# Another order of steps in a four-block attention and mixture-of-experts kernel on eight cores

## The chip, the cores and the metric

The kernel runs on one Trainium2 chip, as one program on all 8 of its cores (cores 0 to 3 are one die, 4 to 7 the other). The cores don't talk to each other. The metric is the device time of the slowest core in microseconds (us); smaller is better.

## What is computed

Four blocks follow each other, on x of 4 batches x 512 positions x 256 features:

```python
x = x + tanh(g_xattn[0]) * xattn0(layernorm(x), ctx, ctx, ...)   # 16 heads, relative positions, causal
x = x + tanh(g_ffn[0])   * ffn0(layernorm(x), Wr, Wi, Wo)        # 8 experts, top 2, two linear maps
x = x + tanh(g_xattn[1]) * xattn1(layernorm(x), ctx, ctx, mask)  # 16 heads, masked keys
x = x + tanh(g_ffn[1])   * block(layernorm(x), ...)              # attention over the 4 batches, then 8 experts, top 2, gelu
```

In the first block the scores are q.k plus a shifted q.position term. In the second the two maps of each expert have nothing between them, so the kernel multiplies them into one 256x256 matrix per expert ("fold"). In the fourth, the attention runs over the batch axis (length 4, causal), and each expert is a 256 to 512 map, gelu, and a 512 to 256 map.

## The kernel before

**Tiling.** Each core takes every eighth query position: 64 positions of each batch, 256 rows in all, which are two tiles of 128 rows (tile 0 is batches 0 and 1, tile 1 batches 2 and 3). Keys and values are computed for all 512 positions on every core. Attention work comes in *units*: a unit is a pair of heads of one batch, 128 rows (64 queries x 2 heads) by 512 keys. A batch has 8 units (SLOTS), a *group* is 4 of them (PAIRS), a layer has 32, so units 0 to 31 are the first cross-attention and 32 to 63 the second.

**One list of steps.** `schedule()` (L81) writes one list by hand, and every engine goes through this list and does its own part of each step, in order, so the place of a step in the list is its place in the queue of TensorE (PE), VectorE (DVE), ScalarE (ACT), GpSimd (POOL) and SyncE (SP, the DMA queue) alike. Each engine waits on semaphores for what it needs; a wait holds all that stands behind it on that engine.

**A unit** (`attend()`, L186). For unit u: `scores` (PE products L713 for a whole group at once; DVE L1247 adds shift or mask and finds the least), `exponentials` (ACT L1035), `turn_p` (PE transposes L790, copied out of the bank by ACT or DVE, L923) two units later in the first layer and three in the second (lags), and per group `inverse` (DVE), `weigh` (PE L805 and L809, probabilities times values) and `gather` (DVE L1263 to L1266, which empties the bank of `weigh` into `attended`). In r = u mod 4, r = 0 and r = 1 each carry two `scores` on DVE. `weigh` stands at the end of a unit; `gather` stands near the front of the next one, behind that unit's two `scores`.

**Banks.** PSUM banks are used in rings (L230): "project" has two banks (0 and 7) for keys, values, folds, mixes, `weigh`, `turn_x`, `route` and the like; "scores" has four; "turned" has two (5 and 6). A product into "project" needs the bank that was filled two such steps earlier to be drained.

**Around the units.** `fillers` spread keys, values and the eight folds over the units of each batch. `beside` puts the work on x between them: `first_block(t)` (project_out, norm, route, gates, four mixes, norm, new queries) from units 20 and 36 on (FIRST_BLOCK, FIRST_BLOCK_AT), and `second_block(0)` from unit 54 on (BESIDE, FIRST_TILE). A "norm" of `beside` stands behind `gather` at the front of its unit, all other steps of `beside` at the unit's end. Units 64 to 69 are the tail of the loop, where only turn_p, weigh and gather are left.

**Relative positions.** `relative` products are copied to SBUF (`keep_relative` L926), written to DRAM and read back shifted (SP L587 and L603, `skewed`); the fold's results lie where the relative tiles were, so the first fold waits for all those writes (L1285).

**Experts.** After the loop `expert_steps()` (L148) gives, for each tile, `hidden` (PE L873, gelu on ACT L1061) and `experts` (PE L890, DVE L1368). In the second tile weights and hidden values are split into two parts (`parts_h`, `split`). `second_block(1)` runs between them (SECOND_TILE).

**The opening** loads inputs, holds PE busy with 13 + 4 products that nobody reads (WARM_UPS, MORE_WARM_UPS), normalizes x, makes queries, positions (L730), and the first keys and values.

## Time and profile before

| | us |
|---|---|
| median of 2 runs | 299.51 (295.07 and 303.95) |
| the profiled execution, its own time | 294.58 |
| span of its slowest core (core 1) | 292.8 |
| spans of the 8 cores | 281.7 to 292.8 |

| engine, core 1 | busy us | share |
|---|---|---|
| PE | 251.6 | 86% |
| DVE | 177.5 | 61% |
| ACT | 154.9 | 53% |
| POOL | 24.0 | 8% |

The profile shows one execution. Its page gives the slowest core; every view can be asked for each core. Busy time says how much an engine does; the idle time ahead of an instruction, and what ended it, says what the engine waited for. The granted clock is 1.00 where TensorE ran at 2.4 GHz and 0.50 where it ran at 1.2 GHz.

### The profile page before, as it was taken

The page shows a single profiled execution, that of the slowest core. Times are in us where ns is not written, and L with a number is a line of the kernel's source. Part 1 is how long each engine was busy: PE and PEld are TensorE (multiplying, and loading weights), DVE is VectorE, ACT ScalarE, POOL GpSimd, SP SyncE. Part 2 cuts the span into 40 slices and gives each one's busy share as a digit, 9 for nine tenths or more (in the row PEclk, how much of TensorE's full clock was granted, in tenths as well). Part 3 has the DMA queues.
Part 4 walks back from the last instruction along what each step waited for, and adds up shares of the span by engine and source line. Part 5 has one row for each costly group of instructions (what it writes and reads, how often), then busy time and mean ns, then how long its engine had stood idle before and what let it go on. Part 6 is the DMA issues. An engine that isn't in the chain of part 4 may idle for free.

```text
span 292.8 us, 6019 instructions; the slowest of 8 cores (281.7 to 292.8 us)
## 1 busy us (share of the span) xinstructions
PE 251.6 (86%) x2194; PEld 205.5 (70%) x2194; DVE 177.5 (61%) x473; ACT 154.9 (53%) x325; POOL 24.0 (8%) x39
## 2 busy tenths in 40 slices
PE   8768799999958697969876796996976999998995
PEld 7525668878746476848764675884645979998995
DVE  1383747777526729375768265888674649627843
ACT  1626637877536443528854232887751317439731
POOL 1650023020000100010010001002001200000000
PEclk9979959999999999977999597999797799999999
DMA  6994899999999824000051009709800000000000
GB/s 154 297 232 104 224 251 263 261 186 254 274 286 270 219 56 144 2 0 2 2 192 37 0 1 296 279 6 286 286 4 0 2 1 2 0 0 2 18 2 18
DMA packets 28684, 35.98 MB, mean 123 GB/s; under 512 B 2800, under 2 KB 20848, under 8 KB 28528
## 3 DMA queue, kind: packets, MB, share of 16 engines
q1 hardware_dynamic: 27920, 34.81, 42.9%
q10 hardware_dynamic: 736, 0.79, 1.0%
q8 instruction: 18, 0.29, 0.4%
q14 instruction: 10, 0.08, 0.1%
HBM read 27.01 MB, written 8.59 MB: 122 GB/s over the span
## 4 chain that ended last, share of the span: by engine, by line
PE 58%; DVE 16%; DMA 8%; issue 7%; SPq 5%; ACT 4%; ACTq 1%; POOL 1%; DVEq 0%
PE bank L873 9%; PE bank L890 8%; PE bank L762 6%; PE bank L775 6%; PE bank L790 6%; DMA scr_rel<-rel 5%; PE bank L713 5%; PE bank L841 3%; PE bank L783 3%; DMA biases<-in_const 3%; DVE probs L1247 2%; PE bank L805 2%; PE bank L849 2%; PE bank L730 2%; PE bank L819 2%
## 5 line engine op out<-in xcount | busy, mean ns | idle before, releaser
L1035 ACT ACTIVATE probs<-probs,small 128x512 f32<-128x512 f32 x64 | 45.9, 718 | 7.6 <-DVE small L1247 7.6
L790 PE MATMUL bank<-const,probs 128*128 128x128 f32 x256 | 40.3, 285 | 3.4 <-ACT turned_p L923 3.0
L790 PEld LDWEIGHTS bank<-const,probs 128*128 128x128 f32 x256 | 30.4, 145 | 13.5 <-issue 5.6
L923 ACT ACTIVATE turned_p<-bank 128x352 f32<-128x352 f32 (+1 forms) x58 | 30.0, 519 | 16.2 <-PE bank L790 16.1
L873 PEld LDWEIGHTS bank<-xT,w 128*128 128x128 f32 x256 | 31.3, 198 | 1.0 <-issue 0.6
L873 PE MATMUL bank<-xT,w 128*128 128x128 f32 x256 | 31.9, 281 | 0.0
L1247 DVE CUSTOM_DVE_ANT_0 probs<-bank,skew 128x512 f32<-128x512 f32 x32 | 20.8, 687 | 8.4 <-PE bank L713 4.0
L775 PE MATMUL bank<-wv_high,ctx_high 128*128 128x256 f32 x64 | 19.8, 310 | 5.8 <-DVE attended L1266 5.8
L1061 ACT ACTIVATE hiddenT<-bank 128x512 f32<-128x512 f32 x16 | 9.5, 597 | 26.8 <-PE bank L873 26.8
L1247 DVE CUSTOM_DVE_ANT_0 probs<-bank,mask_f 128x512 f32<-128x512 f32 x32 | 20.5, 687 | 1.9 <-PE bank L713 1.8
L783 PE MATMUL bank<-wo,wi 128*128 128x256 f32 x64 | 15.4, 385 | 5.5 <-DVE attended L1266 3.1
L713 PE MATMUL bank<-keys,query 32*128 32x512 f32 x192 | 17.4, 445 | 2.0 <-ACT rel L933 2.0
L775 PE MATMUL bank<-wv_high,ctx_low 128*128 128x256 f32 x64 | 18.6, 291 | 0.0
L775 PE MATMUL bank<-wv_low,ctx_high 128*128 128x256 f32 x64 | 18.6, 291 | 0.0
L663 POOL TENSOR_SCALAR small<-small 128x1 f32<-128x1 f32 (+1 forms) x11 | 2.4, 218 | 194.0 <-DVE small L1141 194.0
L775 PEld LDWEIGHTS bank<-wv_high,ctx_high 128*128 128x128 f32 x64 | 12.7, 198 | 7.4 <-DVE attended L1266 6.7
L783 PEld LDWEIGHTS bank<-wo,wi 128*128 128x128 f32 x64 | 11.7, 190 | 7.9 <-issue 6.5
L762 PE MATMUL bank<-ctx_high,wk_high 128*128 128x512 f32 x32 | 15.7, 491 | 1.6 <-DVE attended L1266 1.6
L805 PE MATMUL bank<-turned_p,values 128*32 128x128 f32 (+2 forms) x512 | 16.7, 275 | 0.0
L805 PEld LDWEIGHTS bank<-turned_p,values 128*32 128x32 f32 x512 | 13.3, 116 | 3.5 <-issue 3.3
L1299 DVE SCALAR_TENSOR_TENSOR x<-bank,small,x 128x256 f32<-128x256 f32 x16 | 7.7, 483 | 12.6 <-PE bank L841 12.4
L890 PE MATMUL bank<-w,hiddenT 128*128 128x256 f32 x64 | 15.1, 379 | 0.0
(149 smaller groups left out, 522.4 us busy)
## 6 DMA issues: line engine op xcount, KB each, us to landing
w<-in_w SPq DMA_DIRECT2D x16, 512.0 KB, 8.6
scr_rel<-rel SPq DMA_DIRECT2D x16, 256.0 KB, 4.2
...
```

Of the source, the lines that this page charges most:

```text
L713: mm = pe.matmul(psum(unit_step)[:, :], left[quarter(p), half, lefts, columns], right[quarter(p), half, rights, :], start=(i == 0), stop=( ...
L762: mm = pe.matmul(to[:, :], w[:, c, half * P:(half + 1) * P], rows[:, c, b * L:(b + 1) * L], start=(c + i == 0), stop=(c == KC - 1 and i == ...
L775: mm = pe.matmul(to[:, k * D:(k + 1) * D], rows[:, c, at:at + P], w[:, c, :], start=(c + i == 0), stop=(c == KC - 1 and i == len(terms) - 1))
L783: mm = pe.matmul(to[:, half * D:(half + 1) * D], wi[e % 4][:, c, half * P:(half + 1) * P], wo[e % 4][:, c, :], start=(c == 0), stop=(c == ...
L790: mm = pe.transpose(to[:, at - first:at + size], probs[u % 6][:, k * P:(k + 1) * P], const[:, C_IDENT:C_IDENT + P])
L805: pe.matmul(to[rows, first:P], values[b][:, k, at:at + 2 * DH], turned_p[(PAIRS * g + p) % 6][:, start:start + size], start=(k == 0), stop ...
L873: mm = pe.matmul(to[:, f * P:(f + 1) * P], w1[:, e, c, f * P:(f + 1) * P], xT2[:, c, tokens], start=(c == 0), stop=(c == KC - 1))
L890: mm = pe.matmul(to[:, 0:D], rows[:, f, :], w[:, f, :], start=(f + i == 0), stop=(f == F // P - 1 and i == len(terms) - 1))
L923: ins = eng.tensor_copy(to, src) if on_vector(u) else eng.activation(to, src, ACT.Copy)
L1035: act.activation(probs[u % 6][:, :], probs[u % 6][:, :], ACT.Exp, bias=bias, scale=-1.0, accum_out=acc).then_inc(exp_done, 1)
L1061: act.activation(hidden_of(e, t)[:, :, :].rearrange("p f n -> p (f n)"), psum(step)[:, :], ACT.Gelu)\
L1247: dve.tensor_tensor_reduce(probs[u % 6][:, :], psum(step)[:, :], other, 1.0, MOST, ALU.add, ALU.min, to).then_inc(drains(step), 1)
```

## The change

The list of steps is reordered; three numbers and four places in memory go with it.

- *Units*: `weigh` and `gather` of a group stand together at the front of a unit, right behind its `scores` (one unit earlier for `weigh`; `gather` no longer behind the next unit's `scores`). Steps of `beside` at a whole number stand at the front of the unit, those at a half (u + 0.5) at its end.
- *Keys ahead of folds*: the keys of batch 4 (the second layer's first) move from units 8 to 15 to the front of units 16 to 23.
- *Queries*: `query_parts` of both halves are taken at once with `queries`, at the front of units 29 and 45, and `query_rest` at their ends; before, all four steps stood at the end of units 30 and 46.
- *First block*: gates at the front of units 23 and 39, mixes at the ends of 23 to 26 (39 to 42), norm and turn_x at the fronts of 27 and 28 (43 and 44).
- *Second block of tile 0*: begins at unit 53, and all 13 parts stand within the loop.
- *Tail*: the first two `hidden` products stand at the ends of units 65 and 66. `hidden` runs three ahead of `experts` in tile 0, with four buffers; hidden buffers and split buffers change places in memory.
- *Opening*: 7 + 3 warm-up products into bank 7; `positions 0` ahead of `split_context 0` and the second weights' split; query parts between the relative groups; keys 0 behind both skewed reads; half of all relative copies on each of ACT and DVE.
- `on_vector` is written another way and picks the same units.

```diff
-WARM_UPS = 13
-MORE_WARM_UPS = 4
+WARM_UPS = 7
+MORE_WARM_UPS = 3
...
-    s += [("split_weights", 0, 0), ("split_context", 0), ("split_weights", 0, 1), ("query_parts", 0, 0), ("query_parts", 0, 1),
-          ("query_rest", 0, 0), ("positions", 0), ("query_rest", 0, 1), ("positions", 1), ("load_context", 2), ("load_wk",)]
-    s += relative_group(0) + relative_group(1) + both("keys", 0)
-    s += [("query_parts", 1, 0), ("query_rest", 1, 0), ("skewed", 0)] + relative_group(2)
-    s += [("query_parts", 1, 1), ("query_rest", 1, 1), ("skewed", 1)] + both("values", 0) + [("split_context", 1)]
-    s += relative_group(3) + [("skewed", 2), ("skewed", 3), ("write_negs",)]
+    s += [("split_weights", 0, 0), ("query_parts", 0, 0), ("query_rest", 0, 0), ("positions", 0), ("split_context", 0), ("split_weights", 0, 1),
+          ("query_parts", 0, 1), ("query_rest", 0, 1), ("positions", 1)]
+    s += [("load_context", 2), ("load_wk",)]
+    s += relative_group(0) + [("query_parts", 1, 0), ("query_rest", 1, 0)] + relative_group(1)
+    s += [("query_parts", 1, 1), ("query_rest", 1, 1), ("skewed", 0), ("skewed", 1), ("split_context", 1)]
+    s += both("keys", 0) + relative_group(2) + [("skewed", 2), ("skewed", 3), ("write_negs",)] + both("values", 0) + relative_group(3)
...
-               1: [("load_weights",), ("add_bias",)] + both("keys", 3) + [("split_weights", 1, 0)] + both("values", 3)
-                  + both("keys", 4),
-               2: [("fold", e) for e in range(E // 2)] + [("split_weights", 1, 1), ("pair_queries", 1)] + [("fold", e) for e in range(E // 2, E)],
+               1: [("load_weights",), ("add_bias",)] + both("keys", 3) + [("split_weights", 1, 0)] + both("values", 3),
+               2: both("keys", 4) + [("fold", e) for e in range(E // 2)] + [("split_weights", 1, 1), ("pair_queries", 1)] + [("fold", e) for e in range(E // 2, E)],
...
+    for n, at in enumerate(TAIL_HIDDEN):
+        beside[at].append(("hidden", n, 0))
     s += attend(fillers, ahead=4, lags=(2, 3), beside=beside)
-    s += first[-2] + first[-1] + second[0]
+    s += second[0]
...
-BESIDE = SLOTS * (B + B // TT) + PAIRS + 2
+BESIDE = SLOTS * (B + B // TT) + PAIRS + 1
...
-FIRST_BLOCK_AT = [0, 1, 1, 2, 3, 4, 5, 6, 7, 8, 8, 9, 10]
+FIRST_BLOCK_AT = [0, 0.5, 1.5, 2.5, 3, 3.5, 4.5, 5.5, 6.5, 7, 8, 9, 9, 9.5]
...
-FIRST_TILE = [0, 1, 3, 5, 7, 8, 9, 12, 13, 14, 15]
-SECOND_TILE = [1, 2, 3, 4, 4, 6, 11, 12, 13, 14, 15, 16]
+FIRST_TILE = [0, 0.5, 1.5, 2.5, 3.5, 4, 5.5, 8, 9, 9.5, 11, 12, 15.5]
+SECOND_TILE = [2, 3, 4, 5, 5, 7, 12, 13, 13, 14, 15, 16]
...
-HIDDEN_SETS = 3
-SPLIT_AT = [5, 8, 9, 15, 18, 21, 24, 27]
+HIDDEN_SETS = 4
+TAIL_HIDDEN = [2 * B * SLOTS + 1.5, 2 * B * SLOTS + 2.5]
+SPLIT_AT = [6, 11, 14, 15, 18, 21, 24, 27]
...
-    ahead = 2
+    ahead = 3
...
-    steps += [[(kind, 2, half, t) for kind in ("query_parts", "query_rest") for half in range(KC)]]
+    steps += [[(kind, 2, half, t) for half in range(KC)] for kind in ("query_parts", "query_rest")]
...
         s += [("scores", v) for v in early]
-        s += [("gather", v // PAIRS) for v in ended]
-        s += [step for step in beside.get(u, []) if step[0] == "norm"]
+        s += [(kind, v // PAIRS) for v in found for kind in ("weigh", "gather")]
+        s += beside.get(u, [])
...
-        s += [("weigh", v // PAIRS) for v in found]
-        s += [step for step in beside.get(u, []) if step[0] != "norm"]
+        s += beside.get(u + 0.5, [])
...
-        hiddenT = [place(f"hiddenT{i}", [P, F // P, P], at=at_turned + 2048 * i) for i in range(HIDDEN_SETS)]
+        hiddenT = [place(f"hiddenT{i}", [P, F // P, P], at=at_fold + 2048 * i) for i in range(HIDDEN_SETS)]
...
-                pe.matmul(bank[6][:, 0:TAIL], negs[:, 0:P], negs[:, :], start=True, stop=True)
+                pe.matmul(bank[7][:, 0:TAIL], negs[:, 0:P], negs[:, :], start=True, stop=True)
...
-            return u % 4 < 3 if u < SLOTS * 2 else u % 2 == 0
...
-            return u % 4 == 0 and B * SLOTS <= u < BESIDE
+            return u % 4 == 0 and B * SLOTS <= u <= BESIDE
```

## Rows read from the trace of the kernel before

**Rows 1.** The page's first part, slowest core: busy us, share of the span, instructions

```profile
PE 251.6 (86%) x2194; PEld 205.5 (70%) x2194; DVE 177.5 (61%) x473; ACT 154.9 (53%) x325; POOL 24.0 (8%) x39
```

**Rows 2.** Windows, core 1: length, busy of PE, PEld, DVE, ACT, POOL, clock, DMA

```profile
95.30:192.80 97.50, 80.51 (x741) 65.41 (x742) 60.32 (x190) 50.66 (x123) 3.13 (x8) 0.91 0.29 92
192.80:209.50 16.70, 13.84 (x190) 10.95 (x194) 13.21 (x43) 12.58 (x32) 1.56 (x4) 0.91 0.74 223
192.80:228.40 35.60, 28.66 (x336) 21.09 (x337) 23.97 (x83) 20.57 (x50) 2.34 (x6) 0.88 0.39 120
```

**Rows 3.** PE's timeline, core 1: start, us, what, and in brackets the idle before

```profile
97.46 1.10 PE L819 MATMUL bank<-wo,attended 128*128 128x256 f32 x4 [1.62 <-issue]
101.50 0.44 PE L741 MATMUL bank<-const,xn 128*128 128x128 f32 x2 [0.77 <-DVE xn L1154]
115.16 0.39 PE L775 MATMUL bank<-wv_high,ctx_high 128*128 128x256 f32 x1 [1.64 <-DVE attended L1266]
129.12 0.69 PE L741 MATMUL bank<-const,xn 128*128 128x128 f32 x2 [2.80 <-DVE xn L1154]
147.22 1.10 PE L819 MATMUL bank<-wo,attended 128*128 128x256 f32 x4 [1.62 <-issue]
151.18 0.44 PE L741 MATMUL bank<-const,xn 128*128 128x128 f32 x2 [1.03 <-DVE xn L1154]
163.00 0.58 PE L775 MATMUL bank<-wv_high,ctx_high 128*128 128x256 f32 x1 [4.17 <-DVE attended L1266]
177.64 0.44 PE L741 MATMUL bank<-const,xn 128*128 128x128 f32 x2 [0.77 <-DVE xn L1154]
179.63 0.79 PE L762 MATMUL bank<-ctx_high,wk_high 128*128 128x512 f32 x1 [1.55 <-DVE attended L1266]
```

**Rows 4.** DVE's timeline, core 1, from the gates to the gather

```profile
156.20 0.15 DVE L1116 TENSOR_REDUCE small<-g_p 128x1 f32<-128x8 f32 x1
...
158.60 0.69 DVE L1247 CUSTOM_DVE_ANT_0 probs<-bank,mask_f 128x512 f32<-128x512 f32 x1
...
162.72 0.22 DVE L1266 TENSOR_TENSOR attended<-joined,bank 128x64 f32<-128x64 f32 x1
```

**Rows 5.** Core 1, DVE and ACT: taking new query rows

```profile
134.94 1.13 DVE L1221 TENSOR_SCALAR query_f<-bank,small 128x128 f32<-128x128 f32 x4 [0.67 <-PE bank L751]
135.74 0.78 ACT L991 ACTIVATE query<-query_f 128x256 fp32r<-128x256 f32 x2
```

**Rows 6.** DVE's timeline, core 1: waits for the DMA round of relative scores

```profile
82.89 0.69 DVE L1247 CUSTOM_DVE_ANT_0 probs<-bank,skew 128x512 f32<-128x512 f32 x1 [3.95 <-DMA skew<-scr_rel]
88.09 0.69 DVE L1288 TENSOR_TENSOR folded_low<-bank,folded_high 128x512 fp32r<-128x512 f32 x1 [3.11 <-DMA scr_rel<-rel]
```

**Rows 7.** Core 1, opening: DVE, PE, ACT

```profile
14.42 2.76 DVE L1179 COPY rk_pairs<-rk 128x512 f32<-128x512 f32 x1
1.08 7.65 PE L684 MATMUL bank<-negs 128*128 128x248 f32 x26 [1.08 <-POOL negs L653]
35.08 1.04 ACT L1019 ACTIVATE ctx_high<-ctx 128x1024 fp32r<-128x1024 f32 x1
36.75 2.65 PE L713 MATMUL bank<-keys,query 32*128 32x512 f32 x12 [1.99 <-ACT rel L933]
```

**Rows 8.** Core 0, opening: DVE and PE

```profile
11.31 0.61 DVE L1179 COPY rk_pairs<-rk 128x512 f32<-128x512 f32 x1
11.79 1.97 PE L751 MATMUL bank<-xT,wq_pairs 128*128 128x256 f32 x8 [1.42 <-ACT xT L972]
13.59 3.60 PE L730 MATMUL bank<-pos,rk_pairs 128*128 128x512 f32 x8
```

**Rows 9.** All cores: span and mean granted clock

```profile
core 3: 292.5 us, clock 0.928
```

**Rows 10.** Groups of ACT instructions by form: count, busy us, mean ns, idle before

```profile
L1061 ACT ACTIVATE hiddenT<-bank 128x512 f32<-128x512 f32 x16 | 9.5, 597 | 26.8 <-PE bank L873 26.8
L1061 ACT ACT_TABLE_LOAD x3 | 3.8, 1283 | 0.1
```

29 lines of the change are left out of this document (14 added, 15 removed).

## The prediction

> **What bounds the kernel now.** I read the page's busy times first, then the spans of the cores, then windows by stage, then the timelines of PE, DVE, ACT and SP around every stretch in which PE stands idle. The page says that PE is busy for 251.6 us of the 292.8 [rows 1]; DVE has 177.5 and ACT 154.9. So PE is the resource that sets the time, and what is to be won without taking work away is its idle time and its time at the lower clock. The cores differ: core 3 takes 292.5 us, nearly as long as the slowest, core 1 [rows 9], so a gain that only core 1 has is worth at most 0.3 us. I count only what all cores have.
>
> Where PE is idle: in the stretch from the 20th unit to the 52nd (95.3 to 192.8) PE is busy for 80.51 us of 97.50, so 17.0 us are idle, and its mean granted clock is 0.91 [rows 2]. Nearly all of this idle time is nine waits [rows 3]. Two are project_out waiting for the gather ahead of it (1.62 each, put down to "issue"). Three are a keys or values product that needs the bank of a weigh that DVE has not yet emptied: 1.64, 4.17 and 1.55. Four are turn_x waiting for a norm: 0.77, 2.80, 1.03 and 0.77. The sum is 3.24 + 7.36 + 5.37 = 15.97 us. The reader is to see why: the 4.17 us are DVE's order. From the gates' first reduction at 156.20 to the gather's end at 162.94 DVE works through gates (2.40 us, to 158.60), four scores and a mix before it comes to the gather [rows 4], while PE has nothing it may write into.
>
> In the tail of attention and the block after it (192.8 to 228.4) PE is busy for 28.66 us of 35.60, idle for 6.94; DVE has 23.97 [rows 2]. From 228.4 on PE is almost never idle: the experts are pure PE time and the change takes none of their products away.
>
> **The change part by part, against the profiled execution's own 294.58 us** (span 292.8 and 1.8 around it). The faster of the two runs, 295.07, agrees with it within 0.2%; the median of the two, 299.51, is 1.7% above it. My number is for an execution like the profiled one.
>
> *Weigh and gather at the front, beside steps at fronts and ends.* Nothing is added or removed; 16 weighs and 16 gathers move. PE reaches weigh one unit after the last turn_p of its group, so its inputs are copied by then. In the second layer DVE does two scores first and the weigh runs beside them; in the first layer DVE stands at the gather until PE has done the weigh, about as long as the weigh, and behind it wait only low parts of fillers. The project_outs come one unit after the gather that they need: 3.2 us of waits go. The bank waits go: 7.4 us. The norms stand in another unit than the turn_x that needs them, with POOL's root between: 5.4 us go. That is the 15.97.
>
> What comes instead, from the same rows. (1) Queries at the front of units 29 and 45 with query_parts right behind: ACT's two copies (0.78) wait for DVE's four (1.13) [rows 5], and these for the PE product (1.97 for two tiles in the opening [rows 8], about half of that for one); the exponentials, the next turn_p copy and so the next weigh stand behind. Late by 1.0 + 1.1 + 0.4 = 2.5, of which the filler product and the turn_p ahead on PE cover about half: 1.3 twice, 2.6. Bounds: 0 and 2 x 2.5. (2) The first mix now stands right behind the last fold; its DVE half, 0.69 [rows 6], is uncovered: 0.7 once (0 to 1.4). (3) Gates (2.40) ahead of the first mix of each tile: DVE is late by them, but scores, weigh and a filler lie on PE meanwhile: 0.5 twice, 1.0 (0 to 4.8). (4) A turn_x's copy that the queries wait for: 0.5 twice, 1.0 (0 to 2). Sum 5.3. Net -10.67, between -16 and about -3.
>
> *Clock.* A mean of 0.91 over 97.5 us [rows 2] means 17.6 us at 1.2 GHz, so 8.8 us of lost PE time; the first values product after the 4.17 us wait takes 0.58 where the same one after a wait of 1.64 takes 0.39 [rows 3], so the low clock follows the long wait. But the clock is low in places with short waits too. I take -1.0, between 0 and -4.
>
> *Keys ahead of folds.* Two keys products leave units 14 and 15 and stand at units 16 and 17. The scores of unit 16 wait for the read of skewed rows until 82.89, and the first fold's low half for the last relative writes until 88.09 [rows 6]. Both are set by SP's queue, which issues without a pause there, not by PE. PE comes sooner by these two products (an estimate: under 3.6 us, what two products of the same width take in full precision [rows 8]), does the keys in the wait, and then the third fold can't start before the first is drained, after 88.09 as now. So the keys are hidden, and the folds are not sooner: 0. Bounds: 0 and -3.1. If this cover were gone, they would cost up to those 3.6.
>
> *Opening.* The scores of group 0 wait 1.99 us for ACT's copies of relative rows, which stand behind the split of context 1 (1.04) [rows 7]. The split and both query parts go ahead, and ACT has two copies of four where it had three: -1.5 (0 to -1.99). Against it, the split of context 0 now stands on ACT between the two position copies, so the second relative group comes 1.0 later (0 to 1.7, with the other weights' copy). POOL's subtractions move away from DVE's copy of paired positions, which took 2.76 us on core 1 beside them and 0.61 on core 0 ahead of them [rows 7, 8]: 2.15 for core 1 alone, so nothing in my sum. Warm-ups: 26 instructions took 7.65 us [rows 7], and twelve of them go. PE then stands idle before the first turn_x. If the clock is low in queries and positions (1.97 and 3.60 on core 0 [rows 8]), both take twice that: +5.57. I take +1.0 (0 to 5.57). The opening's sum: -1.5 + 1.0 + 1.0 = +0.5.
>
> The Trainium skill ("TensorE: Matmul & The Clock Gate", section "What's actually happening") says that the slow clock is the default state and that activity releases it, which speaks against taking warm-ups away. By that rule alone the warm-ups' term would be +5.57 in place of +1.0, and the sum 285.0; it bears on the third rival.
>
> *Tail and the block of tile 0.* The chain qkv, across, project_a, norm, turn_x, route moves five units ahead, and two hidden products fill the tail, where PE is idle 6.94 us. But DVE has 23.97 - 13.21 = 10.8 us of work behind 209.5, most of which moves ahead into a stretch where it is busy for 13.21 of 16.70 already, 3.5 free [rows 2]. Bounds 0 and -6.9; I take -3.0, under the middle because DVE becomes the tighter one there.
>
> *Tables.* Gates of tile 0 (exp) now come after two gelus, so ACT loads two more tables, 1.28 each [rows 10]: 2.6 us on ACT. Cover: ACT waits 26.8 us for hidden products in the expert stage [rows 10]; weigh 15 is two units later than the copy that the first load delays. Cost 0; without the cover 2.6. The Trainium skill ("ScalarE: Activation LUTs", "Table sets: the hidden batching unit") says to batch activations by table set, and prices a switch at about 2.66 us with its drain: by it ACT would lose 5.3 us rather than 2.6, which the 26.8 would still hide.
>
> *Experts.* Three ahead, four buffers, later splits: PE is dense there; 0.
>
> **Sum:** 294.58 - 10.67 - 1.0 + 0 + 0.5 - 3.0 = 280.4 us.
>
> **Rivals.**
> - *Half of it comes back as other waits.* DVE runs in order; in the stretches where it has a backlog the waits only move. For it: DVE is busy 60.3 of 97.5 us with bursts. Against: it is then idle for long in between. Half of the 14.2: 287.5.
> - *The change doesn't do what it says:* the waits are the effect of a chain scores, exponentials, turn_p, weigh that is as long in any order, and all gains are below 2%. For it: the clock falls anyway. Against: DVE and ACT are far from full over the same stretch [rows 2]. About 293.
> - *The opening stays at 1.2 GHz:* queries and positions at half speed throughout cost 5.57 where the sum holds 1.0: 280.4 + 4.6 = 285.0. For it: the idle time before turn_x grows. Against: queries wait for ACT on core 0 as it is (1.42 [rows 8]), and the clock stood up to that.
> - *Slower: DVE stands at the gather.* The gather follows its weigh at once, so DVE waits for PE at each of 16 groups, with norms, gates and low halves queued behind, and PE then waits for their banks. Price: if DVE stands w us per group and PE gets it back in full, 16 w. At w = 0.9 this eats the whole gain (14.2); at w = 1.3 the time is 280.4 + 20.8 = 301.2. For it: PE is the later engine in most units. Against: PE has queued products of its own while DVE waits.
>
> **How the numbers follow.** Forecast 0.57; half 0.15; opening slow 0.10; no effect 0.11; slower 0.07. The likeliest one's own range is 273 to 286, from the bounds of the middle (-16 to -3) and the tail (0 to -6.9), which don't all fall on one side. The range takes in the opening and most of the half case: 272 to 291. What can be told from no change here is about 2%, 289 us and less for faster, 300.5 and more for slower. Faster: 0.57 + 0.10 + 0.11 of the half case = 0.78; same 0.04 + 0.11 = 0.15; slower 0.07.
>
> **What would show it.** Right: the nine waits of PE are gone or under 0.8 us each; PE's idle time from unit 20 to unit 52 is near 6 us in place of 17; the stretch takes about 86 us; the first hidden product starts before the loop's last weigh, and two more table loads lie on ACT. Wrong: DVE waits for PE ahead of its gathers for more than 0.9 us each on average; ACT's exponentials behind query_parts are over 2.5 us late; queries in the opening take near 3.9 us; the last scores of unit 63 come later against unit 52 by more than the tail behind them shrinks.

## The result and the profile after

| | before | after |
|---|---|---|
| median, measured side by side, us | 295.97 (10 runs, 291.51 to 303.95) | 288.69 (11 runs, 285.54 to 293.9) |
| profiled execution, own time | 294.58 | 285.54 |
| span of the slowest core | 292.8 | 283.8 (core 2) |

The ratio is 0.977, with an interval from 0.969 to 0.986: 2.3% faster, where 4.8% was forecast; 288.7 lies inside the range of 272 to 291. In some executions, here called disturbed, the cores of a die show a lower granted clock throughout, and ratios and the medians called undisturbed (287.8 for the changed kernel) leave them out.

The page of the changed kernel, slowest core; its first line answers to [rows 1]:

```profile
PE 244.4 (86%) x2180; PEld 199.0 (70%) x2180; DVE 177.5 (63%) x477; ACT 154.8 (55%) x323; POOL 24.5 (9%) x39
...
PEclk9797999999977979999999999999799999999999
DMA  6996999989996960300015059329700000000000
```

DVE and ACT do the same work as before, PE has 7.2 us less of it, and its share of the span is unchanged. No product of the computation was taken away; what fell is the time per product (the clock) and fourteen warm-up instructions.

To see where the time went, the start of the scores of each unit was read from DVE's timeline on all eight cores. Medians over the cores, in us (the medians of stages needn't add up):

| kernel | to unit 12 | 12 to 20 | unit 20 at | 20 to 24 | 20 to 52 | 52 to 60 | 60 to end | 52 to end | slowest span |
|---|---|---|---|---|---|---|---|---|---|
| before | 66.3 | 25.7 | 93.0 | 17.7 | 95.1 | 14.1 | 84.8 | 98.9 | 292.8 |
| after | 63.9 | 28.5 | 92.1 | 18.6 | 85.3 | 21.9 | 80.0 | 101.9 | 283.8 |
| e1 | 64.2 | 29.0 | 93.2 | 18.6 | 86.1 | 14.9 | 86.3 | 101.2 | 283.3 |
| e2 | 66.1 | 30.1 | 96.3 | 19.5 | 86.6 | 20.4 | 81.5 | 102.0 | 288.5 |
| e3 | 66.0 | 26.3 | 92.5 | 18.6 | 87.3 | 20.4 | 81.6 | 102.0 | 285.7 |
| e4 | 67.5 | 29.8 | 97.6 | 19.6 | 86.5 | 14.9 | 86.3 | 101.3 | 289.3 |
| e6 | 70.3 | 29.4 | 98.5 | 16.5 | 85.8 | 14.9 | 86.4 | 101.3 | 289.1 |
| e8 | 65.4 | 28.7 | 94.0 | 18.6 | 86.9 | 20.5 | 86.3 | 107.2 | 293.7 |
| e9 | 65.0 | 28.7 | 93.5 | 18.6 | 85.3 | 20.5 | 78.3 | 98.8 | 284.1 |
| e10 | 64.9 | 29.1 | 94.3 | 18.6 | 86.0 | 14.9 | 85.8 | 100.7 | 286.3 |
| e11 | 65.1 | 29.0 | 94.6 | 18.5 | 86.0 | 20.4 | 76.9 | 97.4 | 284.6 |
| e12 | 66.1 | 28.5 | 94.9 | 21.1 | 89.1 | 20.4 | 81.4 | 101.9 | 291.0 |
| e13, cores 4 to 7 | 65.4 | 24.2 | 89.6 | 20.0 | 87.6 | 20.4 | 81.6 | 102.0 | 283.5 |
| e14 | 65.0 | 28.6 | 92.8 | 18.6 | 87.5 | 20.6 | 80.0 | 100.5 | 288.0 |
| e16 | 66.0 | 26.4 | 93.7 | 18.6 | 85.3 | 20.6 | 80.8 | 102.0 | 286.9 |
| e18 (after again) | 64.5 | 27.7 | 92.7 | 18.6 | 86.0 | 20.4 | 80.7 | 101.9 | 285.4 |
| e19 | 63.9 | 25.7 | 89.8 | 19.7 | 87.3 | 22.0 | 76.9 | 98.9 | 280.8 |

How far one profile can be trusted is seen from kernels whose steps are the same. Up to unit 20 these are after, e1, e8, e9, e10, e11 and e18: the first scores come at 35.4 to 36.9 us, unit 12 at 63.9 to 65.4, unit 20 at 92.1 to 94.6, and 12 to 20 takes 27.7 to 29.1. From unit 52 on they are after, e2, e3, e13, e16 and e18 (101.9 to 102.0) and e14 (100.5). So a difference of 2.5 us in "unit 20 at" says nothing by itself, and edits behind the opening are better judged from the first scores on: to unit 20 these seven take 55.8 to 57.1, and the kernel before 56.5. Before against after: the middle gives 9.8; the tail costs 3.0; what the opening gains by unit 12 (2.4) is down to 0.9 at unit 20, which is within this noise.

**The middle.** Windows of the changed kernel: core 2 from unit 20 to 52 and from 52 to 60 (columns as in [rows 2]), then the first stretch on core 0.

```profile
96.50:183.40 86.90, 76.10 (x744) 61.12 (x744) 59.98 (x188) 51.17 (x125) 3.50 (x8) 0.98 0.33 103
183.40:203.80 20.40, 16.08 (x211) 12.02 (x210) 15.82 (x52) 11.83 (x31) 1.56 (x4) 0.94 0.71 205
...
95.30:180.60 85.30, 74.50 (x740) 60.02 (x740) 59.96 (x188) 51.13 (x125) 3.49 (x8) 1.00 0.36 107
```

Against [rows 2] the slowest core has 10.8 us of idle PE where there were 17.0, and 76.1 us of busy PE for the same products where there were 80.5. So 6.2 us of the 10.6 are waits, and 4.4 are clock: 0.98 granted in place of 0.91. Core 0 has the same 10.8 us of idle time at a clock of 1.00.

PE's timeline of the changed kernel, core 0, the waits of over half a microsecond in this stretch:

```profile
99.60 0.44 PE L742 MATMUL bank<-const,xn 128*128 128x128 f32 x2 [0.65 <-DVE xn L1151]
101.51 1.97 PE L784 MATMUL bank<-wo,wi 128*128 128x256 f32 x8 [1.47 <-DVE folded_low L1285]
104.98 0.79 PE L806 MATMUL bank<-turned_p,values 128*32 128x128 f32 x29 [0.72 <-DVE folded_low L1285]
111.17 0.47 PE L842 MATMUL bank<-folded_high,xT_high 128*128 128x512 f32 x1 [1.18 <-DVE folded_low L1285]
...
130.29 0.66 PE L791 MATMUL bank<-const,probs 128*128 128x128 f32 x4 [1.47 <-ACT probs L1032]
132.18 0.79 PE L806 MATMUL bank<-turned_p,values 128*32 128x128 f32 x29 [1.23 <-DVE expand L1096]
139.35 0.79 PE L806 MATMUL bank<-turned_p,values 128*32 128x128 f32 x29 [0.86 <-DVE expand L1096]
147.12 0.44 PE L742 MATMUL bank<-const,xn 128*128 128x128 f32 x2 [0.55 <-DVE xn L1151]
149.04 0.58 PE L830 MATMUL bank<-router,xT 128*128 128x8 f32 x4 [1.04 <-DVE keys L1193]
```

Of the nine waits of [rows 3] seven are gone and two norm waits survive, at 0.65 and 0.55; the longest wait is 1.47. The nine lines make 9.2 us. Besides the two survivors the 0.72 is old (the kernel before has it at 105.66 on core 1, not among the nine), so 7.3 us are new: chains that were hidden behind the old waits now stand in front.

### The profile page after: what moved, and what is told of

Its sections match the earlier page's. It is cut to its first block, busy times and chain, and to the rows that moved or that the text cites. A ratio compares the mean times of both kernels' runs of the same rounds, so it can differ in the third digit from the quotient of the medians.

```text
span 283.8 us, 5991 instructions; the slowest of 8 cores (273.9 to 283.8 us)
## 1 busy us (share of the span) xinstructions
PE 244.4 (86%) x2180; PEld 199.0 (70%) x2180; DVE 177.5 (63%) x477; ACT 154.8 (55%) x323; POOL 24.5 (9%) x39
## 4 chain that ended last, share of the span: by engine, by line
PE 43%; DVE 21%; DMA 10%; issue 9%; ACT 8%; SPq 5%; POOL 2%; DVEq 0%; POOLq 0%; ACTq 0%
PE bank L874 8%; PE bank L891 7%; PE bank L784 6%; DMA skew<-scr_rel 5%; DVE probs L1244 4%; PE bank L791 3%; PE bank L842 3%; DMA scr_rel<-negs 3%; PE bank L776 3%; SPq L588 3%; PE bank L806 3%; PE bank L714 2%; SPq L604 2%; PE bank L850 2%; DMA x<-in_x 2%
## 5 line engine op out<-in xcount | busy, mean ns | idle before, releaser
L791 PE MATMUL bank<-const,probs 128*128 128x128 f32 x256 | 39.4, 281 | 3.3 <-ACT probs L1032 1.7
L920 ACT ACTIVATE turned_p<-bank 128x352 f32<-128x352 f32 (+1 forms) x58 | 30.1, 520 | 18.0 <-PE bank L791 18.0
L791 PEld LDWEIGHTS bank<-const,probs 128*128 128x128 f32 x256 | 30.1, 143 | 10.5 <-issue 4.5
L874 PE MATMUL bank<-xT,w 128*128 128x128 f32 x256 | 31.0, 276 | 0.0
L874 PEld LDWEIGHTS bank<-xT,w 128*128 128x128 f32 x256 | 30.1, 192 | 0.9 <-issue 0.6
L1244 DVE CUSTOM_DVE_ANT_0 probs<-bank,skew 128x512 f32<-128x512 f32 x32 | 20.6, 686 | 10.0 <-DMA skew<-scr_rel 6.3
L784 PE MATMUL bank<-wo,wi 128*128 128x256 f32 x64 | 19.2, 460 | 6.0 <-DVE keys L1193 4.4
L1058 ACT ACTIVATE hiddenT<-bank 128x512 f32<-128x512 f32 x16 | 9.5, 597 | 23.2 <-PE bank L874 23.2
L806 PE MATMUL bank<-turned_p,values 128*32 128x128 f32 (+2 forms) x512 | 16.0, 268 | 5.8 <-DVE expand L1096 4.2
L784 PEld LDWEIGHTS bank<-wo,wi 128*128 128x128 f32 x64 | 14.5, 236 | 9.2 <-issue 6.8
L776 PE MATMUL bank<-wv_low,ctx_high 128*128 128x256 f32 x64 | 18.0, 282 | 0.0
L763 PE MATMUL bank<-ctx_high,wk_high 128*128 128x512 f32 x32 | 14.7, 459 | 0.0
L776 PEld LDWEIGHTS bank<-wv_high,ctx_high 128*128 128x128 f32 x64 | 12.1, 190 | 3.4 <-DVE keys L1193 1.8
L1285 DVE TENSOR_TENSOR folded_low<-bank,folded_high 128x512 fp32r<-128x512 f32 x8 | 5.5, 690 | 12.3 <-ACT folded_high L1000 12.2
```

The lines of the kernel that those rows point to most:

```text
L763: mm = pe.matmul(to[:, :], w[:, c, half * P:(half + 1) * P], rows[:, c, b * L:(b + 1) * L], start=(c + i == 0), stop=(c == KC - 1 and i == ...
L776: mm = pe.matmul(to[:, k * D:(k + 1) * D], rows[:, c, at:at + P], w[:, c, :], start=(c + i == 0), stop=(c == KC - 1 and i == len(terms) - 1))
L784: mm = pe.matmul(to[:, half * D:(half + 1) * D], wi[e % 4][:, c, half * P:(half + 1) * P], wo[e % 4][:, c, :], start=(c == 0), stop=(c == ...
L791: mm = pe.transpose(to[:, at - first:at + size], probs[u % 6][:, k * P:(k + 1) * P], const[:, C_IDENT:C_IDENT + P])
L806: pe.matmul(to[rows, first:P], values[b][:, k, at:at + 2 * DH], turned_p[(PAIRS * g + p) % 6][:, start:start + size], start=(k == 0), stop ...
L874: mm = pe.matmul(to[:, f * P:(f + 1) * P], w1[:, e, c, f * P:(f + 1) * P], xT2[:, c, tokens], start=(c == 0), stop=(c == KC - 1))
```

## The experiments

**e1: the block of tile 0 and the experts as before.**

```diff
-FIRST_TILE = [0, 0.5, 1.5, 2.5, 3.5, 4, 5.5, 8, 9, 9.5, 11, 12, 15.5]
-SECOND_TILE = [2, 3, 4, 5, 5, 7, 12, 13, 13, 14, 15, 16]
+FIRST_TILE = [0.5, 1, 1.5, 3, 5.5, 7.5, 8.5, 9.5, 12.5, 13.5, 14, 15.5]
+SECOND_TILE = [1, 2, 3, 4, 4, 6, 11, 12, 13, 14, 15, 16]
...
-TAIL_HIDDEN = [2 * B * SLOTS + 1.5, 2 * B * SLOTS + 2.5]
-SPLIT_AT = [6, 11, 14, 15, 18, 21, 24, 27]
+TAIL_HIDDEN = []
+SPLIT_AT = [5, 8, 9, 15, 18, 21, 24, 27]
...
-    ahead = 3
+    ahead = 2
```

> The changed kernel with one part undone: the second block of tile 0, the two hidden products in the tail, the order of experts and splits stand where they stood before the change. Theory (the early chain of tile 0 makes DVE the bound of units 52 to 60, and its waits for POOL and for qkv are paid there): median over the cores of unit 52 to the end falls from 101.9 us to about 98.5, and the time by about 3 us to 286. Rival (the tail part is worth its 4.9 us behind unit 60, and the longer units 52 to 60 only take up time that would be waited for anyway): unit 52 to the end stays within 1 us of 101.9, the time within 1 us of 288.7, or gets worse.

Median 286.7 (4 runs) beside 296.4 for the kernel before on the same chip; the changed kernel was timed on another. From unit 52 on it takes 101.2: only 0.7 less than the changed kernel, and 2.3 more than before, though its steps are those of before but for weigh and gather. So the stage goes with the rival, and the theory's 98.5 did not come.

**e2: the keys behind unit 15 again.**

```diff
-               1: [("load_weights",), ("add_bias",)] + both("keys", 3) + [("split_weights", 1, 0)] + both("values", 3),
-               2: both("keys", 4) + [("fold", e) for e in range(E // 2)] + [("split_weights", 1, 1), ("pair_queries", 1)] + [("fold", e) for e in range(E // 2, E)],
+               1: [("load_weights",), ("add_bias",)] + both("keys", 3) + [("split_weights", 1, 0)] + both("values", 3) + both("keys", 4),
+               2: [("fold", e) for e in range(E // 2)] + [("split_weights", 1, 1), ("pair_queries", 1)] + [("fold", e) for e in range(E // 2, E)],
```

> The changed kernel with the keys of batch 4 back in units 14 and 15, ahead of nothing. Theory (the low parts of these keys stand on DVE behind scores that wait for the DMA round; PE's wait becomes one of 4.4 us, after which the folds run at the lower clock): unit 16 to unit 20 falls from 14.4 us to about 12.7, unit 12 to 16 rises by under 1 us, the sum of both falls by 1 to 2.5 us, and the folds' mean matmul goes from 460 back to about 385 ns. Rival (the DMA round sets both stages in any order, as predicted): unit 12 to 20 stays within 0.5 us.

Median 289.6. Both were wrong: 12 to 20 takes 30.1, longer by 1.6. Unit 20 comes at 96.3, 4.2 later than in the changed kernel, but 1.9 of this are there at the first scores, ahead of anything that the edit moves. On core 5 PE fills both banks with folds and then stands:

```profile
88.78 1.62 PE L784 MATMUL bank<-wo,wi 128*128 128x256 f32 x3 [7.66 <-DVE folded_low L1285]
```

So with early gathers the keys ahead of the folds are worth some 3 us (59.3 from the first scores to unit 20, where the kernels with the same steps take 55.8 to 57.1); the forecast had 0.

**e3: the opening as before** (order, 13 and 4 warm-ups, relative copies).

> The changed kernel with the opening as before the change: its order, 13 and 4 warm-up products, three of four relative copies on ACT in the first 16 units. Theory (the new opening gains 1.8 us up to unit 12, and the wait for the DMA round at unit 16 gives 1.2 of it back): start to unit 12 rises by 1.5 to 2 us, unit 16 is later by 0.5 us at most, the time changes by under 1 us. Rival (the opening carries a share of the gain to the end): the time rises by 2 us.

The profiled execution took 287.5 and the three others, all disturbed, 295.5 to 298.2, so the times settle nothing. Unit 12 is reached 2.1 us later, but unit 20 only 0.4 later: the stage from 12 to 20 takes 26.3 and not 28.5. Something there ends at its own time, as the theory has it.

**e4: all three undone**, so that weigh, gather, the steps beside them and the query rows remain.

> The changed kernel with the tail, the keys and the opening all as before: left are weigh and gather at the front of units, the first block's places and the new query rows. Theory (these alone are the gain; unit 20 to 52 takes 85.3 us in place of 95.1, the rest is as before): the time is 9 to 10 us under the kernel before, a ratio of about 0.968, so faster than the whole change. Rival (parts of the gain depend on the other edits, above all on the keys moved out of the way): ratio 0.977 or more.

Median 291.8 beside 296.4, a ratio of 0.984 over all runs: the rival. The middle keeps its gain (86.5); unit 20 comes at 97.6, that is 4.6 later than before, and unit 52 to the end takes 101.3, as in e1.

**e6: the kernel before with weigh and gather at the front, and nothing else.**

```diff
-        s += [("gather", v // PAIRS) for v in ended]
+        s += [(kind, v // PAIRS) for v in found for kind in ("weigh", "gather")]
         s += [step for step in beside.get(u, []) if step[0] == "norm"]
...
-        s += [("weigh", v // PAIRS) for v in found]
```

> The kernel before, with one thing taken from the change: weigh and gather at the front of the unit, all other steps where they were. Medians over the eight cores of the kernel before: 25.9 us from unit 12 to 20, 95.1 from unit 20 to 52, 98.9 from unit 52 to the end. Theory (the early weigh and gather alone remove the bank waits of 7.4 us and the gather waits of 3.2, the norm waits of 5.4 stay; the same move starves the fold stage and the tail): unit 20 to 52 takes 86 to 89, unit 12 to 20 takes 29 to 31, unit 52 to the end 100 to 102, the whole 1 to 2% faster than before. Rival (the gain comes mostly from the new places of norms, turn_x and project_out): unit 20 to 52 stays at 92 or more.

290.64 against 294.61, ratio 0.987 (0.979 to 0.996), as the theory has it. The middle takes 85.8: 9.3 of the 9.8 us come with this one move alone. The norm waits stay, and so does one bank wait, core 3:

```profile
128.52 0.44 PE L740 MATMUL bank<-const,xn 128*128 128x128 f32 x2 [1.96 <-DVE xn L1153]
147.94 0.44 PE L740 MATMUL bank<-const,xn 128*128 128x128 f32 x2 [1.03 <-DVE xn L1153]
157.50 0.38 PE L774 MATMUL bank<-wv_high,ctx_high 128*128 128x256 f32 x1 [2.11 <-DVE attended L1265]
```

Moving the norms and taking the query rows at once removes these and brings the waits at 130.29 to 149.04 above. The net is about nothing: e4 is e6 with these moves, and from the first scores to unit 52 it takes 148.6 us where e6 takes 148.2. It is also seen what the early gathers cost alone up to unit 20: 5.5 us, all of them behind the first scores.

**e8: the changed kernel, weigh and gather of the last three groups in the places of before.**

```diff
-        s += [(kind, v // PAIRS) for v in found for kind in ("weigh", "gather")]
+        s += [("gather", v // PAIRS) for v in ended if v >= 52]
+        s += [(kind, v // PAIRS) for v in found if not v >= 52 for kind in ("weigh", "gather")]
+        s += [("weigh", v // PAIRS) for v in found if v >= 52]
```

> The changed kernel with weigh and gather of the last three groups back in the places of before (weigh at the end of its unit, gather at the front of the next). The changed kernel takes 101.9 us from unit 52 to the end, of it 11.7 from unit 56 to 60. Theory (in the tail an early gather keeps VectorE standing for TensorE while its other work waits): 99 to 100.5, the gain in units 56 to 60 and behind. Rival (VectorE is the bound in these units by the amount of its work, in whatever order it stands): within 0.5 of 101.9.

Both were wrong: 107.2, worse by 5.3. The last gather is late for project_out. On DVE it now stands behind tile 0's gates, and these wait 5.87 us for ACT, whose exponential stands behind the gelus of the early hidden products and a table load. The two hidden products that could have covered PE's wait have been spent ahead of it. Core 3, DVE and PE:

```profile
212.65 0.16 DVE L1115 TENSOR_REDUCE small<-g_p 128x1 f32<-128x8 f32 x1 [5.87 <-ACT g_p L1042]
...
215.92 1.95 PE L822 MATMUL bank<-wo,attended 128*128 128x256 f32 x4 [4.33 <-issue]
```

**e9: the changed kernel without hidden products in the tail** (the edit of e1 without FIRST_TILE, so the expert order, the splits and the steps of tile 1 go back too); tile 0's chain stays early.

> The changed kernel with only the expert part undone: no hidden product in the tail, the order of the expert products, the splits and the steps of tile 1 as before; the chain of tile 0 stays in its new, early places. Theory (the loss of units 52 to 60 comes from the tile's chain on VectorE, not from the hidden products): units 56 to 60 still take 11 to 12 us, unit 60 to the end 81 to 82.5, the sum from 52 on 102 to 103.5. Rival (the hidden products take the place of work that was sooner wanted, and their later neighbours wait for it): unit 52 to the end takes 100 or less.

98.8, below what the theory gave and within the rival's bound. The two products put into the tail, with the order of steps that goes with them, cost 3.1 us instead of filling idle time.

**e10: e1 with the last four groups' weigh and gather in the old places too.**

> The changed kernel with the tail as before (chain of tile 0, expert order) and the weighs and gathers of the last four groups in the places of before too; opening, keys and the whole middle as changed. With the tail alone undone unit 52 to the end took 101.2 us, before it is 98.9. Theory (the rest of the loss is the early gathers of the tail): 98.5 to 99.5 from unit 52 on, the whole about 3 us under the changed kernel, that is 3 to 4% faster than before. Rival (the rest is the clock, lower there since the middle is denser, or an effect of the stage ahead): 101 or more from unit 52 on, and the whole as the changed kernel.

Ratio 0.983 (0.975 to 0.990), 100.7 from unit 52 on: not the 98.9 of before, so the gathers don't explain the rest. The clock does. Windows from unit 52 to the end: the kernel before on cores 7 and 2, then e10 on core 0 and e1 on core 1:

```profile
187.70:285.30 97.60, 85.65 (x780) 74.95 (x779) 62.18 (x164) 50.05 (x93) 4.69 (x12) 0.98 0.15 47
...
185.70:286.50 100.80, 89.96 (x780) 77.86 (x780) 62.30 (x164) 50.32 (x93) 4.70 (x12) 0.93 0.14 46
```

```profile
181.10:281.70 100.60, 89.67 (x781) 77.91 (x780) 62.32 (x165) 50.47 (x94) 4.69 (x12) 0.93 0.16 46
...
176.50:277.80 101.30, 89.45 (x781) 78.02 (x780) 62.38 (x165) 50.42 (x94) 4.69 (x12) 0.93 0.14 45
```

The kernel before ends in 97.6 us on some cores and in 100.8 on others of the same execution, with the same steps: PE's idle time is 12.0 and 10.8, its busy time 85.7 and 90.0. e10 has the second form's clock on every core (100.6 to 100.7), e1 on five of eight, e6 on seven (0.91 to 0.93): the old tail behind the new middle mostly runs at 0.93. Why was not settled.

So tails are compared by idle time. The changed kernel on cores 6 and 0; e9 on core 7; e11, below, on core 2:

```profile
173.50:273.90 100.40, 84.35 (x781) 73.84 (x780) 62.24 (x165) 53.14 (x96) 4.71 (x12) 1.00 0.14 46
...
180.60:282.70 102.10, 85.90 (x781) 74.98 (x780) 62.32 (x165) 53.11 (x96) 4.69 (x12) 0.98 0.15 45
```

```profile
178.30:276.50 98.20, 85.33 (x781) 75.30 (x780) 62.31 (x165) 50.34 (x94) 4.69 (x12) 0.98 0.15 47
```

```profile
174.20:271.50 97.30, 85.39 (x781) 75.29 (x780) 62.16 (x165) 52.78 (x96) 4.69 (x12) 0.98 0.15 47
```

Length minus PE busy: 16.1 and 16.2 us of idle time in the changed kernel, 12.9 in e9, 11.9 in e11, 12.0 before. The clock is as good or better after; against the first form of before the loss is 4 us of idle PE. Against e1 it is the same 4 us (11.9 idle in e1), but there the better clock gives 3.6 back: PE is busy for 85.9 us in place of 89.5. Most of these 4 us lie behind project_out of tile 1. The changed kernel, PE, core 6:

```profile
208.83 1.10 PE L820 MATMUL bank<-wo,attended 128*128 128x256 f32 x4 [1.03 <-issue]
209.76 3.73 PE L874 MATMUL bank<-xT,w 128*128 128x128 f32 x32
215.88 0.44 PE L742 MATMUL bank<-const,xn 128*128 128x128 f32 x2 [2.38 <-DVE xn L1151]
```

Between project_out and the turn_x that waits for DVE's norm stand two hidden products (3.73). The order of before has three there; with two spent in the tail, only two are left at this place, and the next turn_x of this tile waits 1.14 as well. In e9 three stand there and the first of these waits is 0.36.

**e11: tile 1's turn_x and what follows one expert step later.**

```diff
-SECOND_TILE = [2, 3, 4, 5, 5, 7, 12, 13, 13, 14, 15, 16]
+SECOND_TILE = [2, 3, 5, 6, 6, 8, 12, 13, 13, 15, 16, 17]
```

> The changed kernel with turn_x and what follows it for tile 1 of the last block one expert step later, so that one more expert product lies between project_out and turn_x. The changed kernel has PE waits of 2.38 and 1.14 us ahead of these two turn_x and takes 79.9 us from unit 60 to the end; without hidden products in the tail it is 77.8. Theory (hidden products put into the tail are missing as cover behind it): both waits shrink to under 0.7, unit 60 to the end 77.3 to 78.3. Rival (the two table loads and VectorE's chain are what delays): the later turn_x moves the wait on to qkv or across, and the time stays above 79.

97.4 from unit 52 on, 4.5 less, and 76.9 from unit 60 on: the theory, and a little more. One more product lies between, the wait is 0.64, and the one of 1.14 is gone. PE, core 2:

```profile
209.53 1.10 PE L820 MATMUL bank<-wo,attended 128*128 128x256 f32 x4 [1.03 <-issue]
210.47 3.73 PE L874 MATMUL bank<-xT,w 128*128 128x128 f32 x32
214.04 1.89 PE L891 MATMUL bank<-w,hiddenT 128*128 128x256 f32 x8
216.57 0.44 PE L742 MATMUL bank<-const,xn 128*128 128x128 f32 x2 [0.64 <-DVE xn L1151]
```

e11 keeps the two table loads (ACT busy 52.78, e9 50.34), so they are not what delays here.

**e12: weigh and gather of the first four groups in the places of before** (the edit of e8 with v < 16).

> The changed kernel with weigh and gather of the first four groups (their work lies in units 5 to 20) in the places of before, the others at the front. Unit 12 to 20 takes 25.8 us before, 28.5 changed, and 29.4 with the front places alone; unit 20 is reached at 93.0, 92.1 and about 97. Theory (in the stage of the folds and skewed reads an early gather keeps VectorE, and behind it the low halves on which the folds wait): unit 12 to 20 takes 25.5 to 26.8, unit 20 is reached at 89 to 90.5. Rival (the keys, the DMA of the skewed rows and the clock make it, the gathers don't matter there): within 1 us of 28.5.

12 to 20 takes 28.5, so the rival holds: in the changed kernel the early gathers are not what makes this stage long. The waits of before are only back (core 3: bank wait and project_out), and the next stage is 2.5 us longer.

```profile
78.51 0.50 PE L765 MATMUL bank<-ctx_high,wk_high 128*128 128x512 f32 x1 [1.59 <-DVE attended L1265]
92.36 1.41 PE L822 MATMUL bank<-wo,attended 128*128 128x256 f32 x4 [2.21 <-issue]
```

**e13: the loads of experts 2 and 3 behind the skewed reads of unit 11.** The stage itself, in the changed kernel on core 2: windows (the column before the last is the DMA engines' busy share), then DVE's and PE's rows:

```profile
65.00:70.00 5.00, 4.96 (x41) 4.14 (x42) 3.87 (x11) 3.83 (x9) 0.00 (x0) 1.00 0.97 260
70.00:75.00 5.00, 4.66 (x81) 3.69 (x73) 4.21 (x10) 3.33 (x9) 0.00 (x0) 1.00 1.07 350
75.00:80.00 5.00, 3.53 (x20) 2.57 (x16) 0.00 (x0) 1.36 (x4) 0.00 (x0) 1.00 0.99 284
80.00:85.00 5.00, 2.11 (x5) 1.78 (x6) 3.73 (x10) 1.30 (x3) 0.00 (x0) 0.69 0.99 243
```

```profile
80.83 0.69 DVE L1244 CUSTOM_DVE_ANT_0 probs<-bank,skew 128x512 f32<-128x512 f32 x1 [6.33 <-DMA skew<-scr_rel]
82.89 3.75 PE L784 MATMUL bank<-wo,wi 128*128 128x256 f32 x8 [4.36 <-DVE keys L1193]
```

DVE does nothing from 75 to 80: it stands at the scores of unit 16, whose skewed rows have not landed, and the DMA engines are full. PE stops behind it, and the clock is at 0.69 in the next slice.

```diff
-                    for e in range(4):
+                    for e in range(2):
                         load_expert(e)
+                elif kind == "load_more":
+                    for e in range(2, 4):
+                        load_expert(e)
...
+    beside[11.5] += [("load_more",)]
```

> The changed kernel with the loads of the third and fourth expert's weights (1 MB of the 2 MB that SP's queue issues at the start of unit 8) moved behind the skewed reads of unit 11. In the changed kernel the 16 DMA engines are busy for 0.97 to 1.07 of each 5 us from 65 to 85 us, and the scores of units 16 and 17, with the keys' low half behind them on VectorE and a PE wait of 4.36 us behind that, wait for a skewed read. Theory (the stage up to unit 20 ends when the DMA traffic ahead of it ends, whatever the compute engines save): unit 12 to 20 falls from 28.5 to 25 to 27 us, unit 20 is reached at 89 to 91, and the cores differ by less. Rival (VectorE's own order is the cause, transfers are only near it): within 1 us of 28.5.

On the undisturbed die (cores 4 to 7) 12 to 20 takes 24.2 and unit 20 comes at 89.6. DVE's idle time for skewed reads between 60 and 100 us, summed on each core: 0 to 4.6 us before (median 3.1), 2.3 to 7.4 after (5.0), 0 to 2.6 here (0.0). So the stage ends with the transfers ahead of the reads. Of the 4.3 us, 1.4 come back at units 20 to 24, where the folds take their weights, and 2.3 by unit 52.

**e14: the new query parts and rests half a unit later.**

```diff
-FIRST_BLOCK_AT = [0, 0.5, 1.5, 2.5, 3, 3.5, 4.5, 5.5, 6.5, 7, 8, 9, 9, 9.5]
+FIRST_BLOCK_AT = [0, 0.5, 1.5, 2.5, 3, 3.5, 4.5, 5.5, 6.5, 7, 8, 9, 9.5, 10]
```

> The changed kernel with the query parts and rests of the second layer half a unit later, behind the exponentials (0.5 and 0.5 of a unit later in both tiles). The changed kernel has PE waits of 1.47 (for ACT's probabilities) and 1.24 us (for VectorE's expand) behind the query parts of tile 1, unit 44 to 48 takes 10.17, unit 28 to 32 11.12, and unit 20 to 52 85.3. Theory (ACT's exponentials late behind the query copies is the largest new wait, 1.3 per tile in the forecast): unit 20 to 52 takes 82.5 to 84. Rival (the exponentials then delay the query parts, and the scores of the next group wait for these instead): 85 or more.

The rival: 87.5. The waits of 1.47 and 1.23, which are at the query rows of tile 0 (units 29 and 30) and not of tile 1 as the expectation has it, become one of 2.65, and a second of 2.24 comes for tile 1 (core 0). The bank of the queries is drained late, so taking the rows at once is the right place.

```profile
131.12 0.63 PE L791 MATMUL bank<-const,probs 128*128 128x128 f32 x4 [2.65 <-DVE query_f L1218]
172.17 0.63 PE L791 MATMUL bank<-const,probs 128*128 128x128 f32 x4 [2.24 <-DVE query_f L1218]
```

**e16: 13 and 4 warm-ups in the changed kernel.**

> The changed kernel with 13 and 4 warm-ups in place of 7 and 3. The forecast charged 1.0 us for TensorE's clock in queries and positions with the fewer warm-ups, a rival 5.6. The changed kernel reaches the first scores at 35.4 us and unit 12 at 63.9. Theory (the opening waits for transfers and VectorE, the clock there costs nothing): the first scores within 0.8 us of 35.4, queries within 0.3 us of those of the changed kernel. Rival (the clock costs): queries and positions shorter by over 1 us together, the first scores at 34.4 or sooner.

First scores at 36.1 in place of 35.4: nothing is won, as the theory has it. Queries and positions, PE, of the changed kernel on core 0 and core 2, then of e16 on core 0:

```profile
12.36 1.97 PE L752 MATMUL bank<-xT,wq_pairs 128*128 128x256 f32 x8 [0.39 <-ACT xT L969]
14.16 3.60 PE L731 MATMUL bank<-pos,rk_pairs 128*128 128x512 f32 x8
...
21.31 1.95 PE L714 MATMUL bank<-pos_parts,rel_query 32*128 32x512 f32 x7 [2.64 <-DVE pos_parts L1193]
...
12.09 2.74 PE L752 MATMUL bank<-xT,wq_pairs 128*128 128x256 f32 x8
```

```profile
11.20 1.89 PE L752 MATMUL bank<-xT,wq_pairs 128*128 128x256 f32 x8
14.08 3.67 PE L731 MATMUL bank<-pos,rk_pairs 128*128 128x512 f32 x8 [0.99 <-DVE rk_pairs L1176]
```

On core 0 the products take the same time behind 20 warm-up instructions as behind 34. Not so on every core: with 20 the queries take 2.74 and 2.37 us on two of eight (granted clock 0.50 from 10.3 to 13.7 on core 2), and up to 3.1 in e18; with 34, in e16 and before, 1.97 at most on all. The positions take 3.60 to 3.67 on all cores of after, e16 and e18.

**e15 and e17 to e19: the repairs, timed.** e15 and e19 have the edits of e11 and e13 together, e17 that of e11 alone, e18 is the changed kernel.

> The two edits of the runs before together: expert loads behind the skewed reads, and tile 1's turn_x one expert step later. Unit 52 to the end took 97.4 with the second alone (101.9 in the changed kernel). Theory: the two gains add, since they lie in different stages: 1.5 to 3 us up to unit 20 and 4.5 behind unit 52, the median about 283 (4 to 5% under the kernel before). Rival (the median is set by the slowest core's transfers and clock, which these edits don't touch): 286 or more.

> The changed kernel with tile 1's turn_x and what follows one expert step later, timed beside the changed kernel itself on one chip. Theory (the 4.5 us behind unit 52 lie on every core's path, in the sequence that nothing else covers): 3.5 to 4.5 us under the changed kernel (about 1.4%), and 3.5 to 4% under the kernel before. Rival (the slowest core is set by the stage up to unit 20): less than 2 us under the changed kernel.

> The changed kernel unaltered, as the other half of this comparison: about 2.3% under the kernel before, as in its own measurement (0.969 to 0.986).

> The two repairs together (expert loads behind the skewed reads of unit 11, tile 1 one step later) on the same chip. The stage from unit 12 to 20 took 25.8 us with the later loads where the changed kernel takes 28.5, but unit 20 to 24 took 20.0 in place of 18.6. Theory (transfers bound the stage up to unit 20): 1 to 2 us under the run with tile 1 alone. Rival (the folds then wait for the later loads and give it back): within 1 us of it.

| kernel | median, all runs | median, undisturbed | fastest | ratio to the kernel before (interval) |
|---|---|---|---|---|
| before, chip of e17 to e19 | 297.00 | 296.74 (2) | 293.95 | |
| e18, changed | 291.48 | 286.70 (3) | 285.88 | 0.960 (0.942 to 0.979) |
| e17, tile 1 later | 287.78 | 283.87 (3) | 283.23 | 0.956 (0.935 to 0.976) |
| e19, both | 284.83 | 280.97 (3) | 280.30 | 0.944 (0.930 to 0.957) |
| e15, both, another chip (before 302.13) | 288.64 | 288.64 (4) | 288.14 | 0.956 (0.945 to 0.967) |

The medians fall by 3.7 us with the first repair (2.8 undisturbed, where 3.5 to 4.5 were expected) and by 3.0 more with the second (2.9), where 1 to 2 were expected; the intervals of the three overlap, so the order rests on few executions, on the fastest of each and on the stages. e15 on another chip gave less than its theory (288.6 for 283) and fits its rival (286 or more), on a chip where the kernel before took 302.1 and four cores of e15 had a mean clock of 0.88 even where it counts as undisturbed. The three undisturbed executions of e19 (280.3 to 282.7) lie below all of the changed kernel and of the one before on this chip.

## Why the prediction missed

It was made against the profiled execution: 294.58 less 14.2. Measured on the slowest cores (core 1 before, core 2 after) the stages up to unit 20, to unit 52 and to the end are 95.3, 97.5 and 100.0 before and 96.5, 86.9 and 100.4 after, with 1.8 and 1.7 around the span: -9.0 in place of -14.2. The 288.7 of the median lies 3.2 above the profiled execution, which was the fastest of its eleven; before, the median is 1.4 above.

- **Tail and the block of tile 0, -3.0 with bounds of 0 and -6.9: this step failed.** The slowest core has +0.4, the median over cores +3.0, and PE is idle 4.1 us longer (16.1 for 12.0). The step took PE's idle time in the tail for a hole that the hidden products would fill, and didn't ask what they had covered where they stood: project_out to turn_x of tile 1. It had named DVE as the tighter engine (15.8 of 20.4 us busy in units 52 to 60), rightly, and yet left "nothing" as the worst case. e9 and e11 show the cause; with one more product between, the tail is 1.5 us shorter than before in the medians, and all of that is clock, since the idle time is that of before (11.9): the early chain of tile 0 won no idle time. The prediction's own sign of being wrong was there too: against unit 52 the last scores come 8.7 us later (24.6 for 15.9, medians), and the tail behind them shrinks by 5.7 only (77.3 for 83.0). Beside the old tail in the same kernel (e1), the new one costs 0.7 us and not 3.0: 4.2 us more of idle time, 3.6 less of busy time at the better clock. The other 2.3 come with the old tail as well once it stands behind the new middle (e1, e4, e6), through the clock, and why stays open.
- **Keys ahead of folds, 0, and the opening, +0.5: the second step that failed.** The sum let the opening's result pass through to the end. The opening was better than forecast (unit 12 comes 2.4 us sooner), and next to nothing of it reached unit 20 (0.9, within noise). For the stage from unit 12 to 20 ends when the skewed reads land; e3 moves unit 12 by 2.1 us and unit 20 by 0.4, and e13 takes traffic from ahead of the reads and gets 4.3 us on the undisturbed die. The text had said that SP's queue sets these waits, and still held the keys hidden in them at no cost: the keys' low half stands on DVE behind the scores that wait, which made PE's wait of 4.36. The move is all the same worth some 3 us (e2). With the keys and the opening of before, the gathers in front make the stage worse (e4, e6: unit 20 at 97.6 and 98.5); in the changed kernel they don't (e12). How the edits act on each other there was not taken apart further.
- **Weigh and gather at the front, -10.67: mechanism right, the term of the new waits mis-sized (5.3, where 8.8 can be named).** The old waits went, and PE stood idle for 10.8 us from unit 20 to 52 where "near 6" was forecast: -6.2, not -10.67. Of the new waits that it named, put at 5.3 us, about 4.2 came on core 0: 3.0 at the query rows (1.47 and 1.23 for tile 0, 0.28 for tile 1, for 2.6) and 1.18 at the first mix (for 0.7); the gates and turn_x's copy, 1.0 each, show none. Missing in the sum were another 4.6: a fold behind a low half (1.47 at 101.51), route behind the keys' low half (1.04), weigh behind DVE's expand (0.86), and the two norm waits that stayed (1.20). That the old nine would go or stay under 0.8 each was right; of the other lines six are longer than that. The norm waits, 5.37 us of the forecast, bought nothing that can be seen: e4, which moves norms and query rows, is no faster up to unit 52 than e6, which doesn't.
- **Clock, -1.0 with bounds of 0 and -4: mis-sized.** It gave 4.4 on the slowest core, outside its bounds, and 3.8 in the medians. The two errors in the middle nearly cancel (-10.6 for -11.7, and the stretch of 86.9 for "about 86"), which alone would have looked like a confirmation.
- **Opening, terms:** the bank wait fell from 1.99 to 0.86 (-1.1 for -1.5); the second relative group waits 2.64 where it waited 0.79 on core 0 (+1.9 for +1.0, outside its bound of 1.7 by a little); with fewer warm-ups 0 on core 0 and 0.77 on core 2 in the queries (2.74 for 1.97), and 0 in the positions, for +1.0. By the rule of the Trainium skill ("TensorE: Matmul & The Clock Gate", section "What's actually happening") that activity releases the clock, the term was +5.57. The trace bears it out in kind and not in size: behind fewer warm-ups some cores make their queries partly at 0.50, and the most that it cost in the changed kernel's profile is 0.77.
- **Tables:** two more loads of 1.28 us, with the next activation 1.29 us behind the start of each load where it has its input, so ACT lost the 2.6 us of the forecast and not the 5.3 that stands beside it there. ACT's wait for hidden products fell from 26.8 to 23.2, as their cover was named:

```profile
L1058 ACT ACTIVATE hiddenT<-bank 128x512 f32<-128x512 f32 x16 | 9.5, 597 | 23.2 <-PE bank L874 23.2
L1058 ACT ACT_TABLE_LOAD x4 | 5.1, 1283 | 0.1
L1040 ACT ACT_TABLE_LOAD x2 | 2.6, 1283 | 0.0
```

- **Rivals.** The slower one did not happen, though its mechanism is there: DVE's idle time ahead of the 16 gathers of core 2, below, is 9.1 us (9.1 to 10.7 over the cores, before 0.6 at most), 0.57 for each, under the 0.9 of the text. "The opening stays at 1.2 GHz" fell with e16. Nearest was "half of it comes back": of 16 us of waits 6.2 stayed won. Its 287.5 is close to the measured time by luck, since the clock repaid the middle, and the time was lost in the tail.

```profile
L1260 DVE TENSOR_SCALAR picked<-bank,const x16: 251/283/285, 53.7 to 217.7; 128x64 f32<-128x64 f32 x16
its engine sat idle before it (us, times) until:
  PE bank L810: 9.1, 7
```

Of the gap of 8.3 us between forecast and median, the two repairs win back 6.7 in the medians of one chip (5.7 undisturbed), and the fastest run with both takes 280.3. That the first gap is fully these two is not shown: execution to execution the times scatter by more than each.
